# A fused Mamba and mixture-of-experts block on one core: first batch normalised in halves, half of a gate projection moved

## What was changed

The exponential of the first batch is taken for each half right behind that half's logarithm. VectorE waits for each half's factor by itself, and TensorE starts the convolution of chunk 0 when the first half is scaled. The counts of the later waits on the same semaphore rise by one. At the end, the first of the two halves of expert 7's gate projection (four matmuls into bank WPU) goes ahead of the down projection of expert 5, and with it the wait for its weights; the other half stays where it was.

```diff
@@ -599,7 +599,7 @@
 
             norm(0)
             token(0)
-            pe.wait_ge(s_xn, 2)
+            pe.wait_ge(s_xn, 1)
             u_step(0)
             pe.wait_ge(s_wdt, 2)
             dt_step(0)
@@ -670,9 +670,9 @@
             UP = [DA[:, 0, :], DA[:, 1, :]]
             AC = [BQ[:, 0, :], DA[:, 2, :]]
 
-            def expert_half(e, which):
+            def expert_half(e, which, halves=(0, 1)):
                 to, s_made = ((GP, s_eg), (UP, s_eu))[which]
-                for m in range(2):
+                for m in halves:
                     if which == 0 and m == 0:
                         pe.wait_ge(s_ua, 2)
                     if which == 0 and m == 1:
@@ -694,12 +694,13 @@
                         mm.then_inc(s_dnh, 1)
                 mm.then_inc(s_dn, 1)
 
+            pe.wait_ge(s_egu[1], 16 * (NE // 2))
+            expert_half(NE - 1, 0, (0,))
             pe.wait_ge(s_bs, NSLOT)
             pe.wait_ge(s_lin, 2 * NLOOP)
             pe.wait_ge(s_scan, 4 * NSLOT)
             expert_out(NLOOP - 1)
-            pe.wait_ge(s_egu[1], 16 * (NE // 2))
-            expert_half(NE - 1, 0)
+            expert_half(NE - 1, 0, (1,))
             sum_quad(NSLOT - 1)
             expert_half(NE - 1, 1)
             expert_out(NLOOP)
@@ -726,8 +727,8 @@
                 for h in range(2):
                     act.wait_ge(s_var, 2 * b + h + 1)
                     nc.scalar.activation(SD[:, h, :], DA[:, h, 0:Q], ACT.Ln, bias=EPS_C[:]).then_inc(s_sd, 1)
-                act.wait_ge(s_sd, 2 * (b + 1))
-                nc.scalar.activation(RS, SD, ACT.Exp, scale=-0.5).then_inc(s_rs, 1)
+                    act.wait_ge(s_sd, 2 * b + h + 1)
+                    nc.scalar.activation(RS[:, h, :], SD[:, h, :], ACT.Exp, scale=-0.5).then_inc(s_rs, 1)
 
             def token(step):
                 if step == 0:
@@ -835,7 +836,7 @@
 
             def log_part(k):
                 act.wait_ge(s_var, k + 3)
-                act.wait_ge(s_rs, k + 1)
+                act.wait_ge(s_rs, k + 2)
                 nc.scalar.activation(SDH[:], WD_[:, 0, 0:Q], ACT.Ln, bias=EPS_C[:]).then_inc(s_sd, 1)
 
             def root_part(k):
@@ -952,9 +953,9 @@
 
             def scale(b):
                 nv = XN[:, b, PAD:PAD + LQ].rearrange("p (h i w) -> p h i w", i=R, w=HW)
-                dve.wait_ge(s_rs, b + 1)
                 dve.wait_ge(s_xc, 2 * (b + 1))
                 for h in range(2):
+                    dve.wait_ge(s_rs, h + 1)
                     rs = RS[:, h, :].rearrange("p (h w) -> p h w", w=HW).unsqueeze(2).to_broadcast([P, 12, R, HW])
                     nc.vector.tensor_tensor(nv[:, 12 * h:12 * h + 12], nv[:, 12 * h:12 * h + 12], rs,
                                             ALU.mult).then_inc(s_xn, 1)
@@ -971,7 +972,7 @@
             def scale_part(k):
                 b, h = 1 + k // 2, k % 2
                 nv = XN[:, b, PAD:PAD + LQ].rearrange("p (h i w) -> p h i w", i=R, w=HW)
-                dve.wait_ge(s_rs, k + 2)
+                dve.wait_ge(s_rs, k + 3)
                 dve.wait_ge(s_xc, 2 * b + h + 1)
                 rs = WD_[:, 0, 0:Q].rearrange("p (h w) -> p h w", w=HW).unsqueeze(2).to_broadcast([P, 12, R, HW])
                 nc.vector.tensor_tensor(nv[:, 12 * h:12 * h + 12], nv[:, 12 * h:12 * h + 12], rs,
```

## What the kernel has to compute

```python
x = x + mamba(_ln_c(x))                 # pixel_shuffle, token put in front, scan over L = 2304
# inside mamba: u = silu(causal conv of 4 taps over in_proj(x)); dt = softplus(...)
#   h = exp(dt * A) * h + (dt * u) * B;  y = sum_n(h * C) + u * D;  out_proj(y * silu(z))
t = _to_tokens(x)
# experts: gate, up = xn @ gate_up[e] + bias
#   down = ((clip(up) + 1) * gate * sigmoid(1.702 * gate)) @ down[e] + bias, weighted by the router
t = t + experts(_ln_t(t))
x = _from_tokens(t, x)

def _ln_c(v, eps=1e-06):
    m = jnp.mean(v, axis=1, keepdims=True)
    s = jnp.var(v, axis=1, keepdims=True)
    return (v - m) / jnp.sqrt(s + eps)
```

## Where the time went without the edit

| what | value |
|---|---|
| time, median of 3 runs | 572.63 us (570.09 to 572.73) |
| the profiled execution's own time | 567.46 us |
| its span | 565.7 us |
| busy: VectorE, GpSimd, TensorE, ScalarE | 90%, 87%, 77%, 76% |
| granted TensorE clock over the span | 0.912 |
| convolution of chunk 0 starts | 16.51 us |
| first scan starts | 32.55 us |
| gate and up weights of expert 7: load issued, time to landing | 532.12 us, 3.5 us |
| last VectorE instruction starts | 562.41 us |

### Its profile

One profiled execution on the slowest core, in us unless ns is written; L12 is line 12 of the kernel. 1 busy time (PEld: TensorE's weight loads), 2 busy tenths in 40 slices (PEclk: granted clock), 3 DMA queues, 4 the chain that ended last, 5 costly groups with the idle time before them and its releaser, 6 DMA issues. The chain is left out here.

```text
span 565.7 us, 6225 instructions
## 1 busy us (share of the span) xinstructions
PE 435.4 (77%) x1612; PEld 179.0 (32%) x1612; DVE 506.8 (90%) x541; ACT 432.4 (76%) x700; POOL 491.3 (87%) x148
## 2 busy tenths in 40 slices
PE   5747586868787778787897888697869795869787
PEld 3413141424233323232333233332323241313233
DVE  3459898989999999999999999999999999987874
ACT  2666969787888897888888888889788979864810
POOL 0039999999999999999999999999999999999430
PEclk9878898979797989797999799979988999979989
DMA  6298491929293838384848575766666675842101
GB/s 227 74 251 229 123 222 58 225 72 193 74 189 93 177 90 184 101 186 113 201 115 195 130 180 138 172 153 158 151 157 163 151 176 134 191 116 66 37 19 48
DMA packets 36810, 81.02 MB, mean 143 GB/s; under 512 B 5216, under 2 KB 7152, under 8 KB 34600
## 3 DMA queue, kind: packets, MB, share of 16 engines
q1 hardware_dynamic: 36632, 80.28, 58.6%
q10 hardware_dynamic: 144, 0.36, 0.2%
HBM read 68.22 MB, written 12.40 MB: 143 GB/s over the span
## 5 line engine op out<-in xcount | busy, mean ns | idle before, releaser
L1219 POOL TENSOR_TENSOR PR<-HS,CREP 128x2048 f32<-128x2048 f32 x72 | 326.3, 4532 | 17.5 <-DVE HS L1049 17.2
L1049 DVE TENSOR_TENSOR_SCAN HS<-DA,CARRY,DB 128x512 f32<-128x512 f32 (+1 forms) x256 | 298.8, 1201 | 10.2 <-ACT DA L783 10.2
L783 ACT ACTIVATE DA<-DTREP,AN 128x512 f32<-128x512 f32 x288 | 195.3, 687 | 76.6 <-DVE HS L1049 72.0
L1232 POOL TENSOR_TENSOR DB<-DUREP,BS 128x1024 f32<-128x1024 f32 x72 | 170.8, 2372 | 34.6 <-DMA DUREP<-scr_du 33.6
L547 PE MATMUL BQ<-U,WB 128*128 128x512 f32 x144 | 86.7, 687 | 50.8 <-DVE DB L1031 50.6
L576 PE MATMUL YP<-PR,PB 128*32 128x512 f32 x576 | 88.5, 678 | 30.1 <-POOL PR L1219 29.9
L1031 DVE TENSOR_TENSOR DB<-DUREP,BQ 128x1024 f32<-128x1024 f32 x72 | 86.1, 1195 | 4.9 <-ACT BS L771 3.5
L1049 DVE TENSOR_TENSOR_SCAN HS<-DA,HINIT,DB 128x512 f32<-128x512 f32 (+1 forms) x64 | 62.6, 996 | 3.7 <-ACT DA L783 3.7
L547 PEld LDWEIGHTS BQ<-U,WB 128*128 128x128 f32 x144 | 25.7, 202 | 86.4 <-DVE DB L1031 79.6
L771 ACT ACTIVATE BS<-BQ 128x512 f32<-128x512 f32 x72 | 42.0, 583 | 2.3 <-PE BQ L547 2.1
L508 PE MATMUL WPU<-XN,WU 128*128 128x256 f32 (+1 forms) x190 | 40.5, 361 | 2.7 <-DVE XN L959 2.7
(11 more groups left out here) (151 smaller groups left out, 471.9 us busy)
## 6 DMA issues: line engine op xcount, KB each, us to landing
DUREP<-scr_du SPq DMA_DIRECT2D x68, 256.0 KB, 4.6
DTREP<-scr_dt SPq DMA_DIRECT2D x68, 256.0 KB, 7.4
CREP<-scr_c SPq DMA_DIRECT2D x68, 256.0 KB, 10.3
scr_du<-DU SPq DMA_DIRECT2D x18, 256.0 KB, 2.0
scr_dt<-DTS SPq DMA_DIRECT2D x18, 256.0 KB, 2.0
GU<-in_gate_up SPq DMA_DIRECT2D x8, 512.0 KB, 10.0
X<-in_x SPq DMA_DIRECT2D x4, 576.0 KB, 7.1
DN<-in_down SPq DMA_DIRECT2D x8, 256.0 KB, 8.6
```

Of the source, the lines that this page charges most:

```text
L783: nc.scalar.activation(DA[:, n % RING_A, :], DTREP[k % 2][:, r, :], ACT.Exp, scale=AN[:, 4 * q + r:4 * q + r + 1]).then_inc(s_da, 1)
L1049: ins = nc.vector.tensor_tensor_scan(H[m % 2][:, r, cols], DA[:, n % RING_A, cols], DB[m % 2][:, r, cols], start[:, at:at + 1], ALU.mult, ...
L1219: nc.gpsimd.tensor_tensor(PR[m % 2][:], H[m % 2][:], CREP[k % 2][:, q, :].unsqueeze(1).to_broadcast([P, NR, T]), ALU.mult).then_inc(s_prod, 1)
L1232: nc.gpsimd.tensor_tensor(DB[m % 2][:, 2:4, :], DUREP[k % 2][:, 2:4, :], BS[m % 2][:].unsqueeze(1).to_broadcast([P, 2, T]), ALU.mult).then ...
```

## Forecast, written ahead of the run

The loop was taken as bound by VectorE and GpSimd (90% and 87% busy), with single chains before and after it. 2.2 + 1.7 = 3.9 us off 572.63 us gave about 568.5 us, range 565.8 to 571.2 us.

## Measured

The kernel now needs 1.1% less time.

The changed kernel took 564.33 us, the median of 22 runs (561.98 to 569.89); the kernel before, in 22 runs beside it, took 570.65 us (568.66 to 574.9). The ratio is 0.9886 with a 95% interval of 0.9867 to 0.9905, so about 6.5 us less (5.4 to 7.6). Both kernels scatter by more than 1% from run to run, and the profiled execution of before (567.46 us) was shorter than any of its 22 timed runs.

The account below looks back on a forecast made before the run.

Parts of the forecast that it names:

- The removed wait at the start: Before the first scan: convolution starts about 2.3 us earlier once the first half is scaled; 2.2 us counted.
- The convolution's length: At the start: no term of its own; only the convolution's earlier start was counted, at 2.2 us.
- The moved half of expert 7's gate projection: After the last scan: its four matmuls fill TensorE's 2.66 us idle time, moving everything behind up by about 1.7 us.
- The clock behind the hole: Expert 5's down projection, at granted clock 0.71: filling the idle time may give back up to 1.5 us; nothing counted.
- a possible loss of 0.8 us: At the end: the moved half gate may itself run slow and push the down projection back by 0.8 us.
- The base: Time of the kernel before from which the gain was subtracted: 572.63 us.
- The loop "only slides": Between the two places: expected only to slide; on the other side, another alignment loses the gain, 574.5 us; slower 0.06.

## Review

### Why the prediction was wrong: two clock drops were left out of the sum

The prediction was 4.1 us off 572.63 us, that is 568.5 us with a range of 565.8 to 571.2 us. The kernels took 564.33 us and 570.65 us in 22 runs each, 6.5 us less by the ratio. The direction and both removed waits were right; what TensorE's clock does behind these waits was left out of the sum.

The main cause of the measured gain is that the change takes TensorE's idle time away at two places where everything waits for it, and with it a drop of TensorE's clock behind each. The second place is called the hole here: 2.66 us ahead of expert 5's down projection, behind the last scan. At the end the time from the last scan's start to the last VectorE instruction's start, called the tail here, fell by 3.41 us: 1.72 us for the moved work and 1.69 us for the clock. At the start the first product of GpSimd came 3.1 us earlier on average: 2.2 us for the removed wait and about 0.9 us for the clock. That these add up to just the measured 6.5 us is in part luck. The measured gain has an interval of 5.4 to 7.6 us, and the loop between differs from trace to trace by up to 5 us, which no part of this sum explains. Two of the four profiles with the hole also lose 1.62 us to a slow up projection ahead of it; nothing shows that the change prevents this.

- **The removed wait at the start (2.2 us predicted): right.** From the first logarithm to the convolution it took 2.17 us less. Compared with the trace of before, the first product of GpSimd started 2.14 us earlier in the changed kernel's trace.
- **The convolution's length: the missed term at the start.** The prediction took it as it stood in the one trace of before, 2.42 us in both kernels. That trace was a lucky one: its clock fell too, to 0.54 from 21.8 to 25.5 us, but behind the convolution, where the first scan did not wait for it. In four profiles with the old start the ten matmuls took 2.42, 3.81, 3.98 and 4.11 us, each behind 2.65 us of idle TensorE, at a granted clock of 0.57 in the slowest of them; in three profiles with the new start they took 2.42 us each, behind 0.38 to 0.44 us of idle time. The first product started at 44.01 us on average with the old start, and at 40.92 us with the new one, 3.1 us earlier; 2.17 us of this are the earlier convolution, and about 0.9 us are what its length is worth. That idle time is the cause is supported by the clock up to 25.5 us: it fell in all four profiles with the idle time, and in none of the four others, three with the new start and one with the idle time filled with dead work (convolution 2.32 us). It is no proof, as each kernel has few profiles, and the time of the kernel with the filled start, ratio 1.0005 (0.9964 to 1.0046), shows no gain.
- **The moved half of expert 7's gate projection (1.7 us predicted): right.** It was done 0.3 us after the input of the down projection had come, which then started 2.02 us behind the last scan's start instead of 1.96 us. Dead matmuls in the hole, whose result nothing reads, with the real ones left in place gave a tail of 22.91 us, and the move gave 21.19 us: 1.72 us.
- **The clock behind the hole ("I count nothing for it, on balance"): the step that failed.** The prediction saw the slow down projection, priced its recovery at up to 1.5 us, set a possible loss of 0.8 us against it and counted nothing. The runs gave 1.69 us: with the dead matmuls alone, and nothing of the change, the tail fell from 24.60 to 22.91 us. The trace of before held this already: the down projection's eight matmuls took 5.20 us up to the next work, where such work at full clock takes 3.44 us. The first four took 1.89 us in all four profiles with a filled hole and 2.63 to 3.43 us in all four with the hole. The size varies a little: two of those four have a tail of 24.37 and 24.39 us, against which the clock is worth about 1.5 us. The loss did not occur: the moved half took 1.95 us, at full clock.
- **Alone, the parts took** 568.75 us (start) and 566.84 us (end) against 571.72 us, about 2.9 and 4.2 us less, with intervals of 1.2 to 4.6 and 2.6 to 5.9 us. They agree with 3.1 and 3.4 us, and the second shows that the end is worth more than the 1.7 us of moved work; the first does not exclude that the start is worth its removed wait of 2.2 us alone.
- **The base.** The forecast started from the 572.63 us of three runs. Twenty-two runs gave 570.65 us, and that accounts for 2.0 us of the 4.2 us by which 568.5 us lies above 564.33 us.
- **The loop "only slides": not shown.** From the first product to the last chunk it took 486.7 to 491.8 us in eight profiles, with no order by start or tail that these show: 486.58 and 491.82 us belong to the kernels that held one part of the change each. Whether an earlier start changes the loop stays open.

On TensorE's clock the Trainium skill says in TensorE: Matmul & The Clock Gate, Part 1: "the default state is throttled, and activity releases the throttle". The traces agree: the same four down matmuls took 2.71 us behind an idle stretch of 2.66 us and 1.89 us behind four others, dead or useful. The same part says that the number of slow matmuls varies from run to run of one kernel. The 2.42 and 3.81 us for one convolution in two profiles of the unchanged kernel agree with that.

### What to carry to other kernels

Where TensorE waits on the chain, here for 2.65 us, and then has to work at once, price two things: the wait itself, and the slow matmuls behind it, by the granted clock of that stretch. Here the second was worth 1.69 us at the end and about 0.9 us at the start. Filling such a hole with work moved from behind it takes both, while dead matmuls take the second alone; so dead matmuls split the two costs. One profile shows one throw of the clock, so a stretch behind idle time that looks fast in it should be read in several before it is taken as fast, and the granted clock of the next few microseconds should be read with it.

### What the runs showed that was not expected

Part of the scatter between runs of one kernel sits in single stretches where a group of matmuls on the chain falls into a slow stretch of the clock. The two traces of the kernel before differ by 5.4 us: 1.42 us arise before the first product, with the slow convolution, 2.57 us in the loop, and 1.62 us behind it with a slow up projection, while the tail is 0.21 us shorter. The loop has such places, too. In the run with the start's part alone the four matmuls that average the tokens ran at a granted clock of 0.55 (first window), in the kernel before at 1.00 (second window):

```profile
199.50:203.20 3.70, 3.69 (x5) 1.68 (x6) 1.09 (x2) 3.65 (x7) 3.70 (x2) 0.55 0.02 9
```

```profile
199.90:202.00 2.10, 2.08 (x5) 1.04 (x6) 1.14 (x2) 2.08 (x5) 2.10 (x2) 1.00 0.00 0
```

They took 3.61 us instead of 1.95 us, VectorE waited 2.61 us for them instead of 0.96 us, and the products of GpSimd, which had been 0.45 us ahead of those of before, were 1.24 us behind from there on. This one step is 1.69 us of the 5.1 us by which that trace's loop was longer; the others were not followed up.

VectorE's product of two tensors for expert 6 took 5.17 us beside GpSimd's product of 4.51 us and 1.23 us when GpSimd was idle (the same instruction for expert 7). The Trainium skill's SBUF — State Buffer, in "SBUF: two separate sides", says that such an operation with two SBUF inputs and a GpSimd operation that reads SBUF exclude each other for a whole instruction. The trace agrees: VectorE's ended at 543.18 us, about 1.1 us behind GpSimd's at 542.10 us. It did not hold the end back, since TensorE ran without a pause from 538.26 us to the last output projection.
